# One permutation unit beside every quad in the first three chunks, instead of 20 units beside 16 quads

### Which function is being tuned?

```python
h = emb                                   # (12501, 128) float32
acc = emb
for _ in range(2):
    h = segment_sum(adj_val[:, None] * h[adj_col], adj_row, num_segments=12501)
    acc = acc + h
graph_item_embs = acc / 3
combined = graph_item_embs[items] + item_features[items]      # 1024 sessions x 50 places
seq_hidden = take_along_axis(combined, alias_inputs[..., None], axis=1)
mask = inputs != 0
hs = sum(seq_hidden * mask, 1) / sum(mask, 1)
nh = tanh(concat([flipped emb[:50], seq_hidden]) @ w_1)
nh = sigmoid(nh @ glu1_w.T + glu1_b + (hs @ glu2_w.T)[:, None, :])
beta = nh @ w_2 * mask
sess_emb = sum(beta * seq_hidden, 1)
scores = 12 * l2norm(sess_emb) @ l2norm(graph_item_embs).T    # (1024, 12501)
```

### Which lines change?

In `merged`, for the chunks k = 0, 1 and 2, a round is 12 quads with 12 units in place of 16 quads with 20 units. The 60 units of chunk k+1 then lie beside the first 60 quads of chunk k (five rounds, four of them in the hardware loop and the last one written out) instead of the first 48 (three rounds, two in the loop). The bank's reading (`finish`) comes after quad 60 instead of quad 48, and the rank of chunk k+2 is spread over the 12 quads that are left instead of the last 14 of 24; the ten quads that stood alone between the two are gone. Chunks 3 and 4 and all work done are as before.

```diff
 MIX = 20
+
+EVEN = (12, 12)
 SPREAD = 14
...
             more = units[k + 1] if k + 1 < K else 0
-            rounds = min(QUADS[k] // TURN, more // MIX) if more else QUADS[k] // TURN
+            turn, mix = EVEN if k + 2 < K else (TURN, MIX)
+            rounds = min(QUADS[k] // turn, more // mix) if more else QUADS[k] // turn
+            spread = min(SPREAD, QUADS[k] - rounds * turn)
 
             def one(i):
-                for h in range(TURN):
-                    apply_turn(k, i * TURN, h)
+                for h in range(turn):
+                    apply_turn(k, i * turn, h)
                     if more:
-                        for u in range(h * MIX // TURN, (h + 1) * MIX // TURN):
-                            perm_turn(k + 1, i * MIX, u)
+                        for u in range(h * mix // turn, (h + 1) * mix // turn):
+                            perm_turn(k + 1, i * mix, u)
             loop(eng, rounds - 1, one)
             one(rounds - 1)
-            if more == rounds * MIX > 0:
+            if more == rounds * mix > 0:
                 finish(k + 1)
-            first = QUADS[k] - SPREAD
-            for q in range(rounds * TURN, QUADS[k]):
+            first = QUADS[k] - spread
+            for q in range(rounds * turn, QUADS[k]):
                 if k + 2 < K and q >= first:
                     if q == first:
                         rank_first(k + 2)
-                    for g in range(NBP * (q - first) // SPREAD, NBP * (q - first + 1) // SPREAD):
+                    for g in range(NBP * (q - first) // spread, NBP * (q - first + 1) // spread):
                         rank_group(k + 2, g)
                 apply_turn(k, 0, q)
-                u = rounds * MIX + q - rounds * TURN
+                u = rounds * mix + q - rounds * turn
                 if u < more:
                     perm_turn(k + 1, 0, u)
```

### Where does the old version spend its time?

The page is one execution under the profiler, slowest core; times in us unless marked ns, Lnnn a source line. Parts: engine busy times, 40 slices in busy tenths (PEclk is TensorE's granted clock), DMA queues, the critical chain, the costliest instruction groups (busy, mean ns, idle before and its releaser), DMA issues.

```text
span 4284.7 us, 86928 instructions
## 1 busy us (share of the span) xinstructions
PE 3093.9 (72%) x20226; PEld 2625.3 (61%) x20227; DVE 3335.8 (78%) x10596; ACT 1535.6 (36%) x4545; POOL 2718.9 (63%) x2771
## 2 busy tenths in 40 slices
PE   6969968995996799656456666656556554698888
PEld 4948857884886688655455555555555553354544
DVE  7979989998999899877777777877667666465665
ACT  6948926861883589000000000000000004454543
POOL 0066656656566566677677777777777775776640
PEclk9989989998998899998788888888888887888999
DMA  0011111111111111232432212222122123599993
GB/s 10 0 45 42 41 38 47 41 39 44 40 43 40 41 43 40 64 102 62 117 86 52 53 52 52 53 53 53 52 53 53 52 61 85 52 120 121 133 136 143
DMA packets 150574, 263.10 MB, mean 61 GB/s; under 512 B 48655, under 2 KB 101182, under 8 KB 145182
## 3 DMA queue, kind: packets, MB, share of 16 engines
q0 software_dynamic: 88000, 180.40, 22.9%
q1 hardware_dynamic: 7074, 51.86, 2.9%
q10 hardware_dynamic: 55228, 27.70, 2.3%
HBM read 195.73 MB, written 64.05 MB: 61 GB/s over the span
## 4 chain that ended last, share of the span: by engine, by line
POOL 27%; DVE 25%; issue 19%; PE 16%; DVEq 6%; DMA 6%; POOLq 0%; ACT 0%; ACTq 0%; SPq 0%
POOL arena L558 23%; DVE arena L828 8%; PE ps_app L1164 5%; DVE arena L796 4%; POOL arena L574 4%; DVE arena L751 3%; PE ps_val L1125 3%; DVEq L802 3%; DMA scores<-arena 2%; DMA arena<-combined_rows,idx 2%; DVE arena L758 2%; PE ps_app L1210 2%; PE ps_idx L1122 2%; DVEq L796 1%; DVEq L828 1%
## 5 line engine op out<-in xcount | busy, mean ns | idle before, releaser
L1164 PE MATMUL ps_app<-arena 128*128 x11520 | 1646.7, 304 | 813.9 <-DVE arena L828 408.3
L1164 PEld LDWEIGHTS ps_app<-arena 128*128 128x128 f32 x11520 | 1534.5, 215 | 935.2 <-issue 932.6
L558 POOL DMA_INDIRECT arena<-in_emb,arena x1175 | 1190.0, 1013 | 856.5 <-issue 344.0
L828 DVE TENSOR_TENSOR arena<-arena,ps_app 128x256 f32 x2880 | 1187.4, 412 | 341.2 <-PE ps_app L1164 291.7
L796 DVE TENSOR_SCALAR arena<-iota_r,arena 128x256 f32<-128x256 f32 x2880 | 1196.5, 417 | 234.2 <-issue 213.5
L558 POOL DMA_INDIRECT arena<-h_rows,arena x1175 | 1132.1, 964 | 376.5 <-issue 372.9
L1312 ACT ACTIVATE arena<-arena 125x128 bf16<-125x128 bf16 x3360 | 1065.5, 570 | 200.7 <-DVE arena L749 200.7
L1367 ACT ACTIVATE arena<-arena 128x128 f32 x70 | 20.6, 295 | 1869.1 <-ACTq L1360 1867.7
L1125 PE MATMUL ps_val<-arena 125*128 125x288 bf16 x3600 | 640.9, 287 | 0.0
L1122 PE MATMUL ps_idx<-arena 125*128 125x288 bf16 x2400 | 496.1, 288 | 42.9 <-ACT arena L1312 42.3
L574 POOL DMA_INDIRECT arena<-combined_rows,idx x400 | 387.5, 969 | 182.9 <-issue 116.7
(11 more groups left out here) (224 smaller groups left out, 2003.5 us busy)
## 6 DMA issues: line engine op xcount, KB each, us to landing
scores<-arena SPq DMA_DIRECT2D x32, 1280.0 KB, 18.0
arena<-in_emb,arena POOLq DMA_INDIRECT x1175
arena<-h_rows,arena POOLq DMA_INDIRECT x1175
scores<-arena SPq DMA_DIRECT2D x8, 1130.5 KB, 21.8
arena<-combined_rows,idx POOLq DMA_INDIRECT x400, 14.6
h_rows<-arena ACTq DMA_DIRECT2D x7, 896.0 KB, 4.8
combined_rows<-arena ACTq DMA_DIRECT2D x7, 896.0 KB
arena<-in_emb ACTq DMA_DIRECT2D x6, 896.0 KB
```

Source lines behind the costliest of these rows:

```text
L558: pool.indirect_dma_start(out=gath[:, at:at + D], out_offset=None, in_=table[:, :], in_offset=bass.IndirectOffsetOnAxis(ap=idx_s[:, TG0[k] ...
L828: ins = dve.tensor_tensor(part, part, ps_app[n][:, u, :], ALU.add)
L1164: ins = pe.matmul(ps_app[b][:, u, r * P:r * P + P], hot[:, b, u, r * P:r * P + P], gath[:, bass.ds(offs[u], D)], start=True, stop=True)
```

### How fast was the old version?

| | |
|---|---|
| time, median of 3 (lowest to highest) | 4289.68 us (4288.64 to 4293.86) |
| the profiled execution: its time, its span | 4286.47 us, 4284.7 us |
| busy share of PE, DVE, ACT, POOL | 72%, 78%, 36%, 63% |
| chain that ended last, by engine | POOL 27%, DVE 25%, issue 19%, PE 16%, DVEq 6%, DMA 6% |
| granted TensorE clock, mean | 0.897 of full |

### What did the forecast say?

VectorE was taken as the bound where the change acts. Per chunk, slack -2, turns +3.8 and refill -2.8 made -1 us, for three chunks -3 us: 4287 us, from 4262 to 4304.

### Did it help?

Run time stayed within half a per cent, up by 0.34%.

| | before | after |
|---|---|---|
| time, median of 7 (lowest to highest) | 4293.82 us (4288.29 to 4298.03) | 4308.53 us (4302.23 to 4312.20) |
| ratio | | 1.0034, 95% interval 1.0024 to 1.0043 |
| profiled execution: time, span | 4286.47 us, 4284.7 us | 4312.20 us, 4310.5 us |

The change made the kernel slower by 0.34%, some 15 us, where 4287 us and no change that counts was forecast.

A forecast was written before the change was run, and what follows sets the result against it.

The forecast's parts named there:

- That VectorE bounds the stretch: Mixed stretch of quads with units: VectorE is the bound, busy 23.2 of 25 us; ScalarE waits for it, not the reverse.
- That twelve moved quads cost in the mixed stretch what they cost alone, +37 and -37 us: Twelve quads per chunk move beside units at an unchanged 3.1 us of VectorE each: -37 us there, +37 us here.
- Two more turns: Hardware loop of the mixed stretch: it turns back three times instead of once, costing +3.8 us a chunk.
- One refill of the quads' pipeline less: Reading the banks runs straight into the rank: one refill goes, -1.8 us and perhaps another us, -2.8 us a chunk.
- Slack for TensorE and ScalarE: Mixed stretch: slack there could raise VectorE from 0.93 to 0.96 busy, 8 us a chunk; a quarter counted, -2.
- Later gathers: Next chunk's gathers start 12 quads later; if each chunk waits, three times 20 us, 4350 us; thought hidden by rank and quads.

### Why was the prediction wrong?

**The main cause.** The change put more of the work into a hardware loop and turned that loop more often. In the first three chunks the kernel before has 32 of 48 mixed quads in the loop and one turn back; the changed one has 48 of 60 and three turns. VectorE bounds this stretch. In its timeline a turn of these loops is 2.3 us of idle time on average (2.1 to 2.5), and a quad in the loop costs about 0.25 us more than a written-out one. A chunk took 389.6 us before and 395.9 us after. With nothing in a loop the old arrangement took 378.7 us a chunk (4255.97 us in all) and the changed one 376.3 us (4250.39 us in all). So the loop cost 10.9 us a chunk before and 19.6 us after, 8.7 us more, of which two turns are 4.6 us and the rest, 4.1 us, is 16 more quads at 0.26 us. The arrangement itself gave back 2.4 us. The sum, 8.7 - 2.4 = 6.3 us a chunk, is the difference of the traces, and three chunks make 18.8 us, near the measured 14.7 us.

**That VectorE bounds the stretch: right.** After the change TensorE's quad products waited for VectorE's one-hot rows for 20.3 us out of 225 and ScalarE waited for VectorE for 48.9 us, while VectorE waited only for its own issue.

**That twelve moved quads cost in the mixed stretch what they cost alone, +37 and -37 us: wrong, and the first step that failed.** The sum priced twelve quads a chunk, moved from where they stood alone to beside the units, at 3.1 us in both places. That price came from quads that stood alone, and those were written out. For written-out quads it held: with nothing in a loop, the quads that the change moved beside units cost 2.84 us each, and quads alone 2.95 us. But the change also put 16 more quads into the loop. There their addresses are worked out in registers: a quad with its unit is 40 VectorE instructions in the loop and 24 outside. The time is seen as 0.38 us of idle time per quad in place of 0.13. This is the +4.1 us a chunk that the sum had as zero. The clue was in the trace before: the same four-quad pattern ran at 4.9, 4.9, 4.9 and 6.8 us in the loop and at 4.7, 4.7, 4.7 and 6.5 us in the last, written-out round.

**Two more turns, forecast at +3.8 us a chunk: right in kind, too small.** They were 4.6 us, 2.3 us each as VectorE's idle time, where the prediction took 1.9 us from the busy shares of two windows. In the stop VectorE's program is fetched: a packet of an instruction queue starts 1.0 to 1.3 us after VectorE's branch back, and its next instruction starts 2.7 to 3.0 us after it. In the same arrangement with rounds of 20, which have one turn and 40 quads in the loop, the kernel took 4292.57 us, as before the change. But a turn has no fixed price: with rounds of 4 and thirteen turns a chunk it took 4291.61 us, where a fixed price asked for 4388 us; between the branch and VectorE's next instruction no instruction packet moved there, and 0.2 to 0.3 us went by.

**One refill of the quads' pipeline less, forecast at -2.8 us a chunk: right in kind, too large.** After the change VectorE goes from the last step of reading the banks straight into the rank. Its idle time in the reading and the rank fell from 13.6 to 11.9 us a chunk, 1.7 us. Single chunks differ by as much as 1.5 us, and with nothing in a loop it fell by 0.3 us only, from 11.7 to 11.3, so that the size is not well known. This is VectorE's timeline there, after the change:

```profile
599.29 0.40 DVE L796 CAST arena<-ps_rank 128x235 int32<-128x235 f32 x1 [2.66 <-PE ps_rank L1145]
599.61 0.28 DVE L599 TENSOR_SCALAR arena<-arena 125x240 int32<-125x240 int32 x1
```

**Slack for TensorE and ScalarE, forecast at -2 us a chunk: nothing seen.** VectorE's busy time in the mixed stretch went from 23.19 to 22.90 us out of 25. It had waited for neither of the two, so that their slack could not help it. With nothing in a loop it was 24.36 us in the old arrangement and 24.22 us in the changed one, no gain either: the idle time that VectorE had was the loop's.

**Later gathers, named as the strongest way to slower: did not happen.** GpSimd was idle for 26.6 us before the first gather of chunk 1, but from a chunk's last quad to the next chunk's first it took 19.0 us after and 18.8 us before, and the first quads were 5.4 and 5.0 us apart in chunk 1, as against 5.6 and 5.1 before.

**The range and the sum.** The forecast was -1 us a chunk; measured were +6.3 us. Of the 7.3 us between them the quads in the loop are 4.1, the turns 0.8, and the slack and the refill together 2.4 (4.8 us of gain forecast, 2.4 us measured with nothing in a loop). The measured 4308.5 us lies above the range, which ended at 4304 us. A slower kernel had been given 0.20, though the trace before held the loop's price in plain sight.

### What carries over to other kernels?

When a change regroups work into rounds, count what stands in the hardware loop and how often it turns before pricing the order of the work: here the order was worth 2.4 us a chunk and the loop 10.9 to 19.6 us. Take the price of a moved step from the same kind of place, in a loop or written out, that it moves to. Where idle time of the bounding engine reads "issue", look for what its program does between the instructions, and try the loop's body much smaller or written out.

### What did the runs show of the hardware that was not expected?

The price of a loop's turn depends on the size of the body. Rounds of 12, 16 and 20 quads with their units (some 480 VectorE instructions and more) stopped VectorE for 2.1 to 2.5 us at a turn, rounds of 4 (some 160) not at all, and the instruction queues moved 27 packets in 240 us with rounds of 12 and 2 with rounds of 4. Long straight code showed no such stop: with 60 quads and 60 units written out the quads with a unit kept 4.6 to 5.0 us throughout, but for the first of each chunk, while the instruction queues moved 27 packets in the same 240 us too. The size at which the stop begins was not looked for, but the record narrows it: in the last chunk of the first pass, whose rounds are 16 quads without units (some 400 instructions), VectorE's next instruction also came 2.7 to 5.0 us after the branch, before the change and after it.
